# A two-layer graph kernel on eight cores: the last adjacency step written chunk by chunk, a new order of the row blocks, h_hi of tile 1 straight from x, h of tile 0 on ScalarE, products with a_hi first

## The chip, the cores and the metric

The kernel runs on all 8 cores of one Trainium2 chip (two dies, cores 0 to 3 and 4 to 7). Each core computes 416 of the 3327 output rows; no core waits for another. The metric is the device time of one execution in microseconds (us), that of the slowest core.

## The reference

```python
h = jnp.maximum(_layernorm(x, axis=-1), 0.0)              # x: 3327 x 512
x = x + (adj @ (h @ weight) + bias)                       # adj: 3327 x 3327, about 1% non-zero
h = jnp.maximum(_layernorm(x, axis=-1), 0.0)
x = x + aggregator_factor @ h                             # attention over the pairs where adj == 1.0
...
mask = (1.0 - aggregator_matrix).astype(bool)             # aggregator_matrix: adj of the layer
scores = jnp.where(mask[None], -jnp.inf, scores)
di = jnp.arange(n)
scores = scores.at[:, di, di].set(1e-07)
attn = jax.nn.softmax(scores, axis=2)
aggregator_factor = attn.sum(axis=0) / HEADS
```

The mask is `(1 - adj).astype(bool)`, so a pair counts only where adj is exactly 1.0. Where a core's rows of adj hold no such element, its factor matrix is the identity and the second layer is `x + h`. The kernel counts such elements and branches to a general path only where it finds one; the timed inputs take the short path.

## The kernel before

Each core computes `g = h.T @ adjT` first (a 512 x 416 product over 3328 nodes) and then `g.T @ weight`, so that the big product has the adjacency as its moving operand. To keep 32-bit accuracy with 16-bit products, every operand is split in two f16 parts: `h_hi + h_lo`, `a_hi + a_lo`, `g_hi + g_lo`, `w_hi + w_lo`, and three of the four cross products are formed.

**Adjacency steps.** The nodes are 26 tiles of 128, worked in 17 steps (`STEPS`: 8 steps of one tile, 9 of two). For each tile VectorE (DVE) takes the statistics of a row of x (`x_spread`, L419, then `x_variances`, L425), GpSimd (POOL) turns them into a scale and an offset (`scales`: L287, L289, L292, which signals `stat_done`), and ScalarE (ACT) writes the 32-bit h into PSUM (`make_h`, L360) and its f16 part (`h_high`, L372). DVE subtracts (`h_low`, L452). ACT also makes `a_hi` (`adj_high`, L381) and DVE `a_lo` (`adj_low`, L432). TensorE (PE) waits for `h_hi` and `a_lo` of the step, then forms for each of C = 4 chunks of 128 features the products h_hi x a_hi (L552) and h_hi x a_lo (L553), waits for `h_lo`, and forms h_lo x a_hi (L556): 12 matmuls of 416 columns for a tile, into four PSUM banks `g_acc[c]`.

Tile 0 is special: ACT makes `h_hi` directly from x (L390), and DVE makes the 32-bit h itself (`first_h`, L438) and its low part (`first_h_low`, L444).

**Order.** Every engine runs its own list in the order in which the code is written, and semaphores tie the lists together. On DVE `x_spread` and `x_variances` run some tiles ahead of `adj_low` and `h_low` (`LEAD = 3`). Spare time of ACT goes to `count_ones` (L351), which counts the elements above the limit in `CHUNKS` of adjT.

**Second stage.** After the last step ACT copies `g_hi` (L403) and DVE `g_lo` (L520) chunk by chunk, and PE multiplies them with the weight for the row blocks `BLOCKS` of the core: 0, 1, 2 of 128 rows and LAST of 32 rows, which is laid out as 4 parts of 32 partitions (L604) and joined by a small product with `same_row` (L612). Products are L587 and L588 (g_hi) and L593 (g_lo). For each block DVE adds the product to x + bias (`add_product`, L503), takes statistics (L509, L510), POOL makes `minus_mean` (L299) and the reciprocal deviation (L301), ACT the rectified h (L414), and DVE the output rows (`add_rows`, L515; L539 for LAST). SyncE (SP) issues the stores: LAST, 0, 1, 2. The first warm-up products (L561) multiply zeros.

Of the kernel before, what the change touches and what calls it, by code (L numbers as in the profile page):

```python
# [128 lines left out]
def own_rows(nc, dram, own, psum, stored, flag_made, ctx):  # L129

    with ExitStack() as buffers:
# [274 lines left out]
        def act_rows(act):  # L406
            act.wait_ge(act_counted, len(CHUNKS) - 2)
            nc.scalar.activation(sign[:, 0, 0:1], ones[:], ACT.Copy).then_inc(act_warm, 1)
            act.wait_ge(act_warm, 1)
            for b in range(LAST):  # L410
                if b + 1 < LAST:
                    count_ones(act, LATE_COUNTS[b + 1])
                act.wait_ge(mean_turned, len(STEPS) + b + 1)
                nc.scalar.activation(h2_acc[b], x1[:, b, :], ACT.Relu, bias=minus_mean[:, b:b + 1]).then_inc(h2_made, 1)  # L414

        def dve_tiles(dve):
# [19 lines left out]
            def first_h():  # L436
                dve.wait_ge(stat_done, 1)
                nc.vector.tensor_scalar(h32[0], x[:, 0, :], mv[:, 0, 0:1], line[:, 0, 0:1], ALU.subtract, ALU.mult  # L438
                                        ).then_inc(first_h_made, 1)

            def first_h_low():
                dve.wait_ge(h_hi_made, 1)
                dve.wait_ge(first_h_made, 1)
                nc.vector.scalar_tensor_tensor(out=h_lo[:, 0, :], in0=h32[0], scalar=0.0, in1=h_hi[:, 0, :],  # L444
# [695 lines left out]
```

## Time and profile before

| what | value |
|---|---|
| median of 3 runs | 83.95 us (83.74 to 84.13) |
| the profiled execution's own time | 83.88 us |
| its span on the slowest core (core 7) | 82.8 us |
| spans of the other cores | 80.9 to 81.8 us |
| mean granted TensorE clock | core 7 0.967, the others 0.970 to 0.984 |
| busy on core 7 | PE 86%, DVE 73%, ACT 73%, POOL 52% of the span |

The span is the time from a core's first instruction to its last. The profiled execution lasted 1.08 us longer than the span of its slowest core. Matmuls are pipelined: a row's duration runs from the issue to the modelled end, so what a matmul costs in a stream is the distance between two starts.

### The profile page before, as it was taken

To read this page: it belongs to the slowest core of one execution; us is meant where nothing else is said; L and a number is where in the kernel's file an instruction comes from. 1 tells how busy PE (TensorE), PEld (TensorE's weight loads), DVE (VectorE), ACT (ScalarE), POOL (GpSimd) and SP (SyncE) were. 2 spreads that over 40 slices of the span, in tenths; PEclk is the share of its full clock that TensorE was granted. 3 is DMA by queue.
4 is the path that set the end of the run, shared out by engine and by line. 5 is a ranking of instruction groups with operands and counts; after the bars stand their busy time and mean duration, and the time that the engine had idled before them with its cause. 6 is when DMAs were issued, how large, how long until landed. Compare 5 with 4: busy or idle time off the path is not lost.

```text
span 82.8 us, 1637 instructions; the slowest of 8 cores (80.9 to 82.8 us)
## 1 busy us (share of the span) xinstructions
PE 71.5 (86%) x416; PEld 37.2 (45%) x416; DVE 60.7 (73%) x123; ACT 60.6 (73%) x86; POOL 43.0 (52%) x88
## 2 busy tenths in 40 slices
PE   0997549999999999999999999999999999995000
PEld 0332224455555555555555555555555545541000
DVE  3154989989999999888888997969900084886950
ACT  0723099499999999999999999999990174888200
POOL 3641452877243453767978778779993000053300
PEclk9999995699999999999999999999999999999995
DMA  0899999999999999999999840000000000000137
GB/s 0 228 171 195 274 312 321 326 309 305 323 358 316 359 319 373 318 329 325 238 311 310 272 105 3 4 0 4 12 0 12 0 4 4 0 4 0 32 132 264
DMA packets 6439, 14.85 MB, mean 179 GB/s; under 512 B 788, under 2 KB 2580, under 8 KB 6292
## 3 DMA queue, kind: packets, MB, share of 16 engines
q1 hardware_dynamic: 6132, 14.41, 57.0%
q10 hardware_dynamic: 288, 0.24, 0.9%
q14 instruction: 14, 0.11, 0.5%
q8 instruction: 5, 0.08, 0.5%
HBM read 13.80 MB, written 0.85 MB: 177 GB/s over the span
## 4 chain that ended last, share of the span: by engine, by line
PE 77%; DMA 9%; DVE 3%; issue 3%; SPq 2%; ACT 2%; DVEq 0%; ACTq 0%
PE psum L552 22%; PE psum L553 22%; PE psum L556 22%; DMA adjT<-adjT_own 9%; PE psum L593 3%; PE psum L587 3%; PE psum L588 3%; DVE rows_out L515 2%; SPq L249 1%; PE psum L604 1%; ACT psum L360 1%; DVE bn L509 1%; DVE x_own L503 1%; ACT h_hi L372 1%; SPq L245 1%
## 5 line engine op out<-in xcount | busy, mean ns | idle before, releaser
L552 PE MATMUL psum<-a_hi,h_hi 128*128 128x416 f16 x104 | 35.9, 345 | 1.2 <-ACT h_hi L372 0.7
L553 PE MATMUL psum<-a_lo,h_hi 128*128 128x416 f16 x104 | 36.0, 347 | 0.0
L556 PE MATMUL psum<-a_hi,h_lo 128*128 128x416 f16 x104 | 21.6, 345 | 1.3 <-DVE h_lo L444 1.3
L419 DVE BATCH_NORM_STATS2 bn<-x 128x6 f32<-128x512 f32 x26 | 17.8, 686 | 2.9 <-DMA x<-x_own 2.9
L360 ACT ACTIVATE psum<-x,line 128x512 f32<-128x512 f32 x25 | 18.7, 772 | 1.2 <-POOL line L292 1.0
L452 DVE TENSOR_TENSOR h_lo<-psum,h_hi 128x1024 f16<-128x1024 f32 (+1 forms) x16 | 15.8, 986 | 3.7 <-ACT h_hi L372 3.7
L287 POOL TENSOR_SCALAR turn<-mv 128x2 f32<-128x2 f32 (+1 forms) x17 | 9.0, 527 | 15.8 <-DVE mv L425 15.6
L381 ACT ACTIVATE a_hi<-adjT 128x832 f16<-128x832 f32 (+1 forms) x17 | 12.3, 725 | 4.4 <-DMA adjT<-adjT_own 4.4
L552 PEld LDWEIGHTS psum<-a_hi,h_hi 128*128 128x128 f16 x104 | 10.3, 99 | 10.4 <-issue 2.7
L556 PEld LDWEIGHTS psum<-a_hi,h_lo 128*128 128x128 f16 x104 | 10.3, 100 | 10.2 <-issue 2.5
L432 DVE SCALAR_TENSOR_TENSOR a_lo<-adjT,a_hi 128x832 f16<-128x832 f32 (+1 forms) x17 | 14.3, 839 | 0.7 <-ACT a_hi L381 0.7
L372 ACT ACTIVATE h_hi<-psum 128x1024 f16<-128x1024 f32 (+1 forms) x16 | 13.4, 837 | 1.5
L553 PEld LDWEIGHTS psum<-a_lo,h_hi 128*128 128x128 f16 x104 | 10.3, 99 | 8.3 <-issue 0.6
L289 POOL TENSOR_TENSOR rstd<-mv,minus_half 128x2 f32<-128x2 f32 (+1 forms) x17 | 10.9, 644 | 1.4
L351 ACT ACTIVATE sign<-adjT,minus_limit 128x832 bf16<-128x832 f32 (+2 forms) x8 | 11.3, 1412 | 0.1
L299 POOL TENSOR_SCALAR minus_mean<-mv 128x1 f32<-128x1 f32 x3 | 0.6, 191 | 13.1 <-DVE mv L510 13.1
L561 PE MATMUL psum<-zeros 128*128 128x512 f16 x16 | 5.5, 521 | 1.9 <-DVE zeros L455 1.9
L520 DVE SCALAR_TENSOR_TENSOR g_lo<-psum,g_hi 128x416 f16<-128x416 f32 x4 | 2.1, 583 | 6.5 <-ACT g_hi L403 6.5
L425 DVE BATCH_NORM_AGGREGATE mv<-bn 128x2 f32<-128x12 f32 x26 | 4.1, 188 | 1.1
L292 POOL TENSOR_TENSOR line<-turn,rstd 128x4 f32<-128x4 f32 (+1 forms) x17 | 3.7, 216 | 2.4
L316 POOL TENSOR_TENSOR w_lo<-w_raw,w_hi 128x512 f16<-128x512 f32 x4 | 4.6, 1158 | 0.3
L403 ACT ACTIVATE g_hi<-psum 128x416 f16<-128x416 f32 x4 | 1.7, 524 | 3.9 <-PE psum L556 3.9
(60 smaller groups left out, 56.1 us busy)
## 6 DMA issues: line engine op xcount, KB each, us to landing
x<-x_own SPq DMA_DIRECT2D x9, 512.0 KB, 15.3
adjT<-adjT_own SPq DMA_DIRECT2D x9, 416.0 KB, 19.0
x<-x_own SPq DMA_DIRECT2D x7, 256.0 KB, 7.8
adjT<-adjT_own SPq DMA_DIRECT2D x7, 208.0 KB, 8.2
w_raw<-w SPq DMA_DIRECT2D x1, 1024.0 KB, 18.3
out<-rows_out SPq DMA_DIRECT2D x3, 256.0 KB, 2.9
bias<-b SPq DMA_DIRECT2D x1, 256.0 KB, 18.0
x<-x_own SPq DMA_DIRECT2D x1, 128.0 KB, 2.8
```

Source lines behind the costliest of these rows:

```text
L287: nc.gpsimd.tensor_scalar(turn[:, of, 1], mv[:, of, 0], -H_SCALE, 1.0, ALU.mult, ALU.mult).then_inc(mean_turned, 1)
L289: nc.gpsimd.tensor_tensor(rstd[:, of], mv[:, of, 1], minus_half[:, 0:n], ALU.pow).then_inc(rstd_done, 1)
L351: nc.scalar.activation(sign[:, 0:n, :], adjT[:, first:first + n, :], ACT.Sign, bias=minus_limit[:], accum_out=ones_seen[:, k:k + 1]).then_ ...
L360: nc.scalar.activation(h32[t % H_RING], x[:, t, :], ACT.Relu, bias=line[:, t, 1:2], scale=line[:, t, 0:1]).then_inc(h_made, 1)
L372: nc.scalar.activation(h_hi[:, slot:slot + n, :], psum[:, bank:bank + n, :], ACT.Copy).then_inc(h_hi_made, 1)
L381: nc.scalar.activation(a_hi[:, slot:slot + n, :], adjT[:, t:t + n, :], ACT.Copy, scale=ADJ_SCALE).then_inc(a_hi_made, 1)
L419: nc.vector.bn_stats(bn6[:, t, 0, :], x[:, t, :]).then_inc(spread_done, 1)
L432: nc.vector.scalar_tensor_tensor(out=a_lo[:, slot:slot + n, :], in0=adjT[:, t:t + n, :], scalar=ADJ_SCALE, in1=a_hi[:, slot:slot + n, :], ...
L452: nc.vector.tensor_tensor(h_lo[:, slot:slot + n, :], psum[:, bank:bank + n, :], h_hi[:, slot:slot + n, :], ALU.subtract).then_inc(h_lo_mad ...
L552: nc.tensor.matmul(g_acc[c], hi, a_hi[:, t % RING, :], start=(t == 0), stop=False)
L553: nc.tensor.matmul(g_acc[c], hi, a_lo[:, t % RING, :], start=False, stop=False)
L556: return nc.tensor.matmul(g_acc[c], h_lo[:, t % RING, c * P:(c + 1) * P], a_hi[:, t % RING, :], start=False, stop=(t == T - 1))
```

## The change

Six edits in one. (1) In the last adjacency step the products run chunk by chunk, so that `g_acc[0]` is finished after 6 matmuls. (2) The first row block takes its products in the order hi, hi, lo within each chunk. (3) The blocks' order on DVE and POOL is 0, 1, LAST, 2 instead of 0, LAST, 1, 2; the output rows of block 0 are formed early; the count chunk of 2 tiles is joined with that of 5; SP stores block 0, LAST, 1 and ACT issues the store of block 2. (4) `h_hi` of tile 1 is made directly from x too, and the 32-bit h of tiles 0 and 1 by ACT. (5) In a step of one tile DVE takes `x_variances` ahead of `h_low` instead of behind. (6) PE waits for `a_hi` and `h_hi`, forms all products with `a_hi`, then waits for `a_lo`.

```diff
-LATE_COUNTS = [(10, 9), (19, 2), (21, 5)]
+LATE_COUNTS = [(10, 9), (19, 7)]
+DIRECT = 2
-        ROW_ORDER = [0, LAST, *range(1, LAST)]
+        ROW_ORDER = [0, 1, LAST, 2]
...
         def sync_stores(sp):
+            store_block(sp, 0)
...
-            for b, (first, rows) in enumerate(BLOCKS[:-1]):
-                sp.wait_ge(rows_made[b], 1)
-                sp.dma_start(dram["out"][first:first + rows, :], rows_out[0:rows, b, :]).then_inc(stored[b], 16)
+            store_block(sp, 1)
...
+            def direct_h_high(t):
+                act.wait_ge(stat_done, t + 1)
+                nc.scalar.activation(h_hi[:, t, :], x[:, t, :], ACT.Relu, bias=line[:, t, 1:2],
+                                     scale=line[:, t, 0:1]).then_inc(h_hi_made, 1)
...
-            act.wait_ge(stat_done, 1)
-            nc.scalar.activation(h_hi[:, 0, :], x[:, 0, :], ACT.Relu, bias=line[:, 0, 1:2],
-                                 scale=line[:, 0, 0:1]).then_inc(h_hi_made, 1)
+            for t in range(DIRECT):
+                direct_h_high(t)
+                if t > 0:
+                    adj_high(t)
+                make_h(t)
...
             for b in range(LAST):
-                if b + 1 < LAST:
-                    count_ones(act, LATE_COUNTS[b + 1])
                 act.wait_ge(mean_turned, len(STEPS) + b + 1)
                 nc.scalar.activation(h2_acc[b], x1[:, b, :], ACT.Relu, bias=minus_mean[:, b:b + 1]).then_inc(h2_made, 1)
+                if b == 0:
+                    count_ones(act, LATE_COUNTS[1])
+            store_block(act, LAST - 1)
...
-            for s, (t, n) in enumerate(STEPS):
+            for s, (t, n) in enumerate(STEPS[:-1]):
+                pe.wait_ge(a_hi_made, s + 1)
                 pe.wait_ge(h_hi_made, s + 1)
+                for k in range(t, t + n):
+                    for c in range(C):
+                        times_high(k, c, a_hi)
                 pe.wait_ge(a_lo_made, s + 1)
...
+            t, n = STEPS[-1]
+            pe.wait_ge(h_hi_made, len(STEPS))
+            pe.wait_ge(a_lo_made, len(STEPS))
+            for c in range(C):
+                for k in range(t, t + n):
+                    times_high(k, c, a_hi)
+                    times_high(k, c, a_lo)
+                if c == 0:
+                    pe.wait_ge(h_lo_made, len(STEPS))
+                for k in range(t, t + n):
+                    mm = times_low(k, c)
+                mm.then_inc(g_done, 1)
```

**The start on DVE**, from the statistics of tile 0 to the second `a_lo` after it. `bn` and `mv` are the statistics (BN_STATS is `x_spread`, BN_AGGR `x_variances`). Before:

```order
L419 BN_STATS bn<-x 128x6 [waits x_in1]
L425 BN_AGGR mv<-bn 128x2 [waits spread_done]
L438 TENSOR_SCALAR psum<-x,mv,line 128x512 [waits stat_done]
L419 BN_STATS bn<-x 128x6 [waits x_in2]
L444 SCALAR_TENSOR_TENSOR h_lo<-psum,h_hi 128x512 [waits h_hi_made,first_h_made]
L425 BN_AGGR mv<-bn 128x2 [waits spread_done]
L432 SCALAR_TENSOR_TENSOR a_lo<-adjT,a_hi 128x416 [waits a_hi_made]
L419 BN_STATS bn<-x 128x6 [waits x_in3]
L452 TENSOR_TENSOR h_lo<-psum,h_hi 128x512 [waits h_hi_made,h_made]
```

The same stretch of DVE now:

```order
L431 BN_STATS bn<-x 128x6 [waits x_in1]
L437 BN_AGGR mv<-bn 128x2 [waits spread_done]
L453 TENSOR_TENSOR h_lo<-psum,h_hi 128x512 [waits h_hi_made,h_made]
L431 BN_STATS bn<-x 128x6 [waits x_in2]
L437 BN_AGGR mv<-bn 128x2 [waits spread_done]
L444 SCALAR_TENSOR_TENSOR a_lo<-adjT,a_hi 128x416 [waits a_hi_made]
L431 BN_STATS bn<-x 128x6 [waits x_in3]
L437 BN_AGGR mv<-bn 128x2 [waits spread_done]
L453 TENSOR_TENSOR h_lo<-psum,h_hi 128x512 [waits h_hi_made,h_made]
```

The 32-bit h of tile 0 left DVE, its `h_lo` stands directly behind the statistics of tile 1, and each single step now has BN_AGGR between BN_STATS and `h_lo`.

**The start on ACT**, from `a_hi` of tile 0 to that of tile 2 (L390 is `h_hi` of tile 0 before). Before:

```order
L381 ACTIVATE a_hi<-adjT 128x416
L390 ACTIVATE h_hi<-x,line 128x512
L381 ACTIVATE a_hi<-adjT 128x416
L360 ACTIVATE psum<-x,line 128x512
L372 ACTIVATE h_hi<-psum 128x512
L381 ACTIVATE a_hi<-adjT 128x416
```

Now (L390 is `adj_high`, L369 `direct_h_high`, L364 `make_h`):

```order
L390 ACTIVATE a_hi<-adjT 128x416 [waits adj_in0]
L369 ACTIVATE h_hi<-x,line 128x512 [waits stat_done]
L364 ACTIVATE psum<-x,line 128x512 [waits stat_done]
L369 ACTIVATE h_hi<-x,line 128x512 [waits stat_done]
L390 ACTIVATE a_hi<-adjT 128x416 [waits adj_in1]
L364 ACTIVATE psum<-x,line 128x512 [waits stat_done]
L390 ACTIVATE a_hi<-adjT 128x416 [waits adj_in2]
```

`a_hi` of tile 1 now stands behind `h_hi` of tile 1, and so behind the second `stat_done`.

**The end on DVE**, from the last `g_lo` to the flag (`link` waits are waits for DVE's own instruction before). Now:

```order
L523 SCALAR_TENSOR_TENSOR g_lo<-psum,g_hi 128x416 [waits g_hi_made] x4
L506 SCALAR_TENSOR_TENSOR x_own<-psum,x_own 128x512 [waits bias_added,product_done]
L529 SCALAR_TENSOR_TENSOR x_last<-psum,x_last 128x128 [waits last_done]
L518 SCALAR_TENSOR_TENSOR rows_out<-psum,rstd_own,x_own 128x512 [waits h2_made,rstd_done]
L506 SCALAR_TENSOR_TENSOR x_own<-psum,x_own 128x512 [waits product_done]
L539 BN_AGGR mv<-psum 128x2 [waits parts_joined]
L541 TENSOR_SCALAR h_last<-x_last,mv 128x128 [waits var_done]
L506 SCALAR_TENSOR_TENSOR x_own<-psum,x_own 128x512 [waits dve_link,product_done]
L544 TENSOR_REDUCE ones_of_row<-ones_seen 128x1 [waits act_counted]
L546 SCALAR_TENSOR_TENSOR rows_last<-h_last,rstd_own,x_last 128x128 [waits rstd_done]
L518 SCALAR_TENSOR_TENSOR rows_out<-psum,rstd_own,x_own 128x512 [waits h2_made,rstd_done] x2
```

(Statistics rows left out.) Before, `x_last` came first, and all three `rows_out` stood behind the reduction:

```order
L525 SCALAR_TENSOR_TENSOR x_last<-psum,x_last 128x128 [waits bias_added,last_done]
L503 SCALAR_TENSOR_TENSOR x_own<-psum,x_own 128x512 [waits product_done]
L534 BN_AGGR mv<-psum 128x2 [waits parts_joined]
L536 TENSOR_SCALAR h_last<-x_last,mv 128x128 [waits var_done]
L503 SCALAR_TENSOR_TENSOR x_own<-psum,x_own 128x512 [waits dve_link,product_done]
L539 SCALAR_TENSOR_TENSOR rows_last<-h_last,rstd_own,x_last 128x128 [waits rstd_done]
L503 SCALAR_TENSOR_TENSOR x_own<-psum,x_own 128x512 [waits product_done]
L543 TENSOR_REDUCE ones_of_row<-ones_seen 128x1 [waits act_counted]
L515 SCALAR_TENSOR_TENSOR rows_out<-psum,rstd_own,x_own 128x512 [waits h2_made,rstd_done] x3
```

One `rows_out` and its store moved ahead of block 1, and `rows_last` moved behind the third `x_own`.

## Rows read from the trace of the kernel before

**Rows 1.** Cores: span and mean granted clock of three of the eight

```profile
core 1: 81.4 us, clock 0.970
...
core 3: 81.8 us, clock 0.982
...
core 7: 82.8 us, clock 0.967
```

**Rows 2.** Chain that ended last, core 7: shares of the span by line

```profile
by line: PE psum L552 22.1%; PE psum L553 22.0%; PE psum L556 21.8%; DMA adjT<-adjT_own 8.7%; PE psum L593 3.3%; PE psum L587 3.1%; PE psum L588 3.1%; issue 2.7%; DVE rows_out L515 1.5%; SPq L249 1.0%; PE psum L604 0.9%; ACT psum L360 0.9%;
```

**Rows 3.** PE timeline, core 7, steps 0 to 3: start us, us, engine, line

```profile
7.92 0.34 PE L552 MATMUL psum<-a_hi,h_hi 128*128 128x416 f16 x1 [0.54 <-ACT h_hi L390]
...
10.83 0.86 PE L556 MATMUL psum<-a_hi,h_lo 128*128 128x416 f16 x4 [1.34 <-DVE h_lo L444]
...
12.36 0.34 PE L552 MATMUL psum<-a_hi,h_hi 128*128 128x416 f16 x1 [0.67 <-ACT h_hi L372]
...
18.26 0.34 PE L552 MATMUL psum<-a_hi,h_hi 128*128 128x416 f16 x1
```

**Rows 4.** Windows, core 7: busy PE, PEld, DVE, ACT, POOL, granted clock, DMA

```profile
14.00:16.00 2.00, 2.00 (x8) 0.80 (x7) 2.00 (x5) 0.98 (x2) 1.61 (x5) 0.50 1.04 321
```

**Rows 5.** Timeline, core 1: line of tile 1, first product of step 3

```profile
9.68 0.19 POOL L292 TENSOR_TENSOR line<-turn,rstd 128x2 f32<-128x2 f32 x1
...
16.55 0.34 PE L552 MATMUL psum<-a_hi,h_hi 128*128 128x416 f16 x1 [0.42 <-ACT h_hi L372]
```

**Rows 6.** Timeline of ACT, DVE and POOL, core 7, the start

```profile
6.85 0.81 ACT L390 ACTIVATE h_hi<-x,line 128x512 f16<-128x512 f32 x1 [0.89 <-POOL line L292]
...
8.58 0.21 DVE L425 BATCH_NORM_AGGREGATE mv<-bn 128x2 f32<-128x12 f32 x1
...
9.91 0.20 POOL L292 TENSOR_TENSOR line<-turn,rstd 128x2 f32<-128x2 f32 x1
10.01 0.67 DVE L444 SCALAR_TENSOR_TENSOR h_lo<-psum,h_hi 128x512 f16<-128x512 f32 x1
...
10.16 0.55 ACT L381 ACTIVATE a_hi<-adjT 128x416 f16<-128x416 f32 x1 [2.50 <-DMA adjT<-adjT_own]
...
11.48 0.60 ACT L372 ACTIVATE h_hi<-psum 128x512 f16<-128x512 f32 x1
```

**Rows 7.** DVE timeline, core 7, one whole single step

```profile
17.09 0.69 DVE L452 TENSOR_TENSOR h_lo<-psum,h_hi 128x512 f16<-128x512 f32 x1 [0.38 <-ACT h_hi L372]
17.70 0.20 DVE L425 BATCH_NORM_AGGREGATE mv<-bn 128x2 f32<-128x12 f32 x1
17.81 0.54 DVE L432 SCALAR_TENSOR_TENSOR a_lo<-adjT,a_hi 128x416 f16<-128x416 f32 x1
18.27 0.69 DVE L419 BATCH_NORM_STATS2 bn<-x 128x6 f32<-128x512 f32 x1
18.89 0.69 DVE L452 TENSOR_TENSOR h_lo<-psum,h_hi 128x512 f16<-128x512 f32 x1
```

**Rows 8.** Timeline, core 7, the end: product, statistics, rows, stores

```profile
66.79 0.38 PE L587 MATMUL psum<-w_hi,g_hi 128*128 128x512 f16 x1
...
75.86 0.69 DVE L503 SCALAR_TENSOR_TENSOR x_own<-psum,x_own 128x512 f32<-128x512 f32 x1 [0.54 <-PE psum L593]
...
77.45 0.21 DVE L510 BATCH_NORM_AGGREGATE mv<-bn 128x2 f32<-128x12 f32 x1
...
78.11 0.69 ACT L414 ACTIVATE psum<-x_own,minus_mean 128x512 f32<-128x512 f32 x1 [1.90 <-POOL minus_mean L299]
...
79.06 0.74 DVE rows_out L515
...
79.22 1.13 SPq L281 DMA_DIRECT2D out<-rows_out  x1
...
80.44 0.38 SPq L281 DMA_DIRECT2D out<-rows_out  x1
...
DMA to landing us min/median/max: 2.3/2.9/2.9
```

More of the change, by code:

```diff
@@ L272, in sync_loads, with store_block @@
                     [PART_ROWS, PART_COLS])).then_inc(last_in, 16)
+        def store_block(engine, b):
+            first, rows = BLOCKS[b]
+            engine.wait_ge(rows_made[b], 1)
+            engine.dma_start(dram["out"][first:first + rows, :], rows_out[0:rows, b, :]).then_inc(stored[b], 16)
         def sync_stores(sp):
+            store_block(sp, 0)
             first, rows = BLOCKS[-1]
@@ L434, in adj_low @@
                                                op1=ALU.subtract).then_inc(a_lo_made, 1)
[L436 to L444, printed above, removed]
-                                               op0=ALU.max, op1=ALU.subtract).then_inc(h_lo_made, 1)
             def h_low(s):
@@ L487, in dve_tiles @@
                     x_spread(t)
+                single = ahead[:1] if len(tiles) > 0 and STEPS[ahead[0]][1] == 1 else []
+                for q in single:
+                    x_variances(q)
                 h_low(s)
@@ L490, in dve_tiles @@
                     x_spread(t)
-                for q in ahead:
+                for q in ahead[len(single):]:
                     x_variances(q)
@@ L531, in dve_rows @@
                                     own_part[:], ALU.mult).then_inc(parts_spread, 1)
-            row_variances(0)
+            add_rows(0)
+            row_variances(1)
             dve.wait_ge(parts_joined, 1)
@@ L536, in dve_rows @@
             linked(nc.vector.tensor_scalar(h2_last[:], x1_last[:], mv[:, T + LAST, 0:1], 0.0, ALU.subtract, ALU.max))
-            row_variances(1)
+            row_variances(2)
+            dve.wait_ge(act_counted, len(CHUNKS))
+            nc.vector.tensor_reduce(ones_of_row[:], ones_seen[:], AX.X, ALU.add).then_inc(ones_summed, 1)
             dve.wait_ge(rstd_done, len(STEPS) + PLACE[LAST] + 1)
@@ L540, in dve_rows @@
                                            op0=ALU.mult, op1=ALU.add).then_inc(rows_made[LAST], 1)
-            row_variances(2)
-            dve.wait_ge(act_counted, len(CHUNKS))
-            nc.vector.tensor_reduce(ones_of_row[:], ones_seen[:], AX.X, ALU.add).then_inc(ones_summed, 1)
-            for b in range(LAST):
-                add_rows(b)
+            add_rows(1)
+            add_rows(2)
             dve.wait_ge(ones_total, 1)
@@ L549, in pe_products, with times_high @@
         def pe_products(pe):
-            def times_high(t, c):
-                hi = h_hi[:, t % RING, c * P:(c + 1) * P]
-                nc.tensor.matmul(g_acc[c], hi, a_hi[:, t % RING, :], start=(t == 0), stop=False)
-                nc.tensor.matmul(g_acc[c], hi, a_lo[:, t % RING, :], start=False, stop=False)
+            def times_high(t, c, a):
+                nc.tensor.matmul(g_acc[c], h_hi[:, t % RING, c * P:(c + 1) * P], a[:, t % RING, :],
+                                 start=(t == 0 and a is a_hi), stop=False)
             def times_low(t, c):
```

44 lines of the change are left out of this document (21 added, 23 removed).

## The prediction

> **What bounds the kernel now.** Read the cores first [rows 1]: core 7 ends last, 82.8 us, the next one (core 3) 81.8. The chain that ended last [rows 2] lies for two thirds of the span on the adjacency products, so a step that starts earlier ends the kernel earlier, one for one, as long as PE is never starved later. On core 7 step 3 starts at 18.26 and the first weight product at 66.79 [rows 3, 8]: 48.53 us for 23 tiles of 12 products, 0.176 us a product, 2.11 us a tile, without a gap. What is open to a change is therefore the time until step 3 starts, and the tail from the first weight product to the end, 82.8 - 66.79 = 16.0 us.
>
> In the start [rows 3] PE forms the 8 high products of step 0 from 7.92 to 9.33, waits 1.3 us for h_lo, forms 4 low ones from 10.83, and starts step 1 at 12.36. So from 9.33 to 12.36, 3.03 us, it had 4 products to do. Right behind that its granted clock fell: 0.50 from 14 to 16 us, with 8 products in 2 us where full clock does 11 [rows 4]. That is the 1.2 GHz level. Core 1 kept its clock and started step 3 at 16.55 [rows 5].
>
> How late would step 3 of core 7 be at full clock? On core 1 it starts 5.1 us after h_hi of tile 1 is done, by the chain h_lo, statistics, POOL, h, h_hi of tile 3 that the wait in its row names. On core 7 that h_hi ends at 12.08 [rows 6], so 17.2. The fallen clock cost 18.26 - 17.2 = 1.1 us, and made this core the last one.
>
> **The start, worked out on core 7.** The 32-bit h of tile 0 goes to ACT, behind h_hi(0), which ends at 7.66: about 7.57 to 8.38. DVE has finished the statistics of tile 1 at 8.79 and takes h_lo(0) directly, starting 0.11 after that BN_AGGR started: 8.69 to 9.38. PE takes it 0.15 later (10.68 to 10.83 in the rows [rows 3, 6]), at 9.53 instead of 10.83, a gap of 0.2, and is through step 0 at 10.23.
>
> Step 1 needs h_hi(1) and a_hi(1). The line of tile 1 is done at 10.11 [rows 6]; h_hi(1) from x is 10.20 to 11.01, a_hi(1) starts 0.09 before that ends and is 10.92 to 11.47 (its adjacency had landed at 10.1). PE starts 0.28 behind (as 12.08 to 12.36): 11.75 instead of 12.36. Instead of 3.03 us with 4 products in them, PE now has 2.42 us with 4.
>
> But a_lo(1) waits for a_hi(1), which stands behind h_hi(1): it starts at 11.58, where before it could start right behind an a_hi that ended at 10.71. From there DVE is the chain. Start to start [rows 7]: a_lo to BN_STATS 0.46, h_lo to the next 0.61, BN_AGGR to the next 0.11. BN_STATS to BN_AGGR, one waiting for the other, is 0.80 (two such links from 75.86 to 77.45 [rows 8]). So a_lo(1) to h_lo(2) is 2 x 0.46 + 3 x 0.80 + 0.61 + 3 x 0.11 = 4.26: h_lo(2) is 15.84 to 16.53, its low products start at 16.68, and step 3 starts 4 products later, at **17.38**, 7.27 us after the line of tile 1. PE starves about 0.6 us before h_lo(1) and 0.8 before h_lo(2). Against 18.26: 0.88 us earlier. Against the 17.2 of a full clock it would be 0.2 later; on core 1, whose line is done at 9.87 [rows 5], 17.14 against 16.55, 0.6 later. The edit is a loss on a core that kept its clock, and a gain on one that did not.
>
> From step 3 on a single step costs DVE 0.46 + 0.80 + 0.11 + 0.61 = 1.98 us (before 1.80, from 17.09 to 18.89 [rows 7]), under PE's 2.11. It holds, with 0.13 us to spare at h_lo(3), growing by 0.13 a step; the two-tile steps are unchanged. The order a_hi first, a_lo later costs nothing: the same 12 products, and the a_lo above is ready when its turn comes. It gains nothing on top either, as a_hi(1) is already counted as the start of step 1. Bounds for the start on core 7: -0.6 us if POOL or an ACT write hold DVE up by 0.3, -1.1 if BN_AGGR need not wait and 1.98 is 1.80.
>
> **The end, worked out from the first weight product (zero at 66.79).** The last step chunk by chunk finishes chunk 0 3.2 us earlier (18 products of 0.176), so g_hi and g_lo of chunks 0 to 2 are hidden under PE, and PE has 9 weight products ahead before it needs chunk 3. Before, it lost 0.1 us in waiting for g_lo. PE then runs 12 products, LAST, 12, the join, 12 without a stop. The product of block 2 was added from 9.07 (75.86) on [rows 8]. Now PE is through 0.1 earlier, 8.97, but DVE stands between: add of block 0 at 2.86, its BN_AGGR 4.45, the three small x_last instructions until 5.5, rows_out of block 0 not before 5.90 (ACT's h2 is ready 1.35 after the start of BN_AGGR: 77.45 to 78.80 [rows 8]), add of block 1 6.56, BN_AGGR 8.15, the joined one 8.27, h_last 8.67, add of block 2 **9.06**. So nothing is gained or lost up to there. BN_AGGR of block 2 is 10.65, h2 of block 2 ends 12.0, and the last rows_out runs 12.1 to 12.85. Before it ran 12.27 to 13.01: it waited behind the rows of blocks 0 and 1, of which block 0 is now done. 0.17 us.
>
> Then the store. Before, the rows were ready at 79.80, and SP, still issuing the store before (1.13 us), started the last one at 80.44 [rows 8]: 0.64 us late, and it landed 2.3 us later. Now ACT issues it at 12.95 on an otherwise empty list. From issue to landing the rows show 2.3 to 2.9, so it lands at 15.25 to 15.85 against 16.0: a gain of 0.15 to 0.75, I take **0.5**, nearer to the 2.3 because only one store of 256 KB is near it instead of two. The flag's reduction and the count of 7 tiles (done by about 8.6) lie beside this. The table load of ACT is done at about 4, before h2 of block 0 is asked for.
>
> A page's rule speaks against this term. The Trainium skill, "DMA: Bandwidth & Descriptors", section "Issuing engines are not separate DMA queues", says that starting DMAs from several engines only saves the sequencer's time to start them, usually small against the DMA. By "usually small" the tail would give 0.2 us and the sum 82.9; the row with 0.64 us of late start decides for the larger value here.
>
> **Sum.** Core 7: 82.8 - 0.88 - 0.5 = 81.4. Core 1: 81.4 + 0.6 - 0.5 = 81.5. Core 3, the second slowest, would be at 81.3 with the tail alone; a start as unlucky as core 1's would bring it to 81.9 and the time to 83.0, inside the range. The slowest core is then at about 81.5, 1.3 us below 82.8. The profiled execution took 83.88 with 82.8, so **82.6 us**; the median of the runs shown is 83.95, 0.07 above that execution, within their spread.
>
> **Rivals.** *The fall of the clock was in the profile alone.* Then the timed runs were set by cores like 1 and 3, where the start loses up to 0.6 and the tail gives 0.5: 81.8 goes to 81.5, 0.3 us, 83.65. For it: one core of eight fell. Against it: without the fall the time would have been near 81.8 + 1.08 = 82.9, and the three runs lie at 83.74 to 84.13. Chance 0.17.
>
> *The clock falls all the same.* PE's longest single wait grows, from 1.3 us to about 1.5 (10.23 to 11.75), and two shorter ones follow. If the clock halves for as long as on core 7 (some 3.5 us), PE loses up to 1.7 us of work, of which the waits before h_lo(1) and h_lo(2) take back 0.7 to 1.4: 83.0 to 84.3, centre 83.6. Against it: most of the idle time between 9.33 and the high products of step 1 is gone. The Trainium skill, "TensorE: Matmul & The Clock Gate", section "What's actually happening", says that the ratio is set by how busy PE has been recently. By that rule the fall itself fits the nearly idle stretch ahead of it, and a start with starved low products stays exposed. Chance 0.12.
>
> *Slower: DVE becomes the bound of the single steps.* The place is BN_AGGR between BN_STATS and h_lo. If a single step costs DVE more than PE's 2.11, each of steps 3 to 7 adds the excess; to end 0.5% above 83.95, at 84.4, it takes 1.8 us over 5 steps, a DVE step of 2.5 us instead of 1.98. For it: the spare at h_lo(3) is only 0.13. Against it: every piece of the 1.98 is in the rows. Chance 0.05 for such a size, 0.08 with smaller excesses on top of a fallen clock.
>
> The forecast itself has 0.63.
>
> **The numbers.** A measurement of this kernel can tell about 0.5%, 0.42 us, from no change. Faster by more (under 83.53): the forecast, and a third of the first two rivals, 0.73. Within: 0.19. Slower: 0.08. The range is 82.1 (start -1.1, tail -0.75) to 83.8, which takes in the first rival and most of the second. If the forecast's mechanism holds, its own range is 82.1 to 83.1.
>
> **What would show it.** Granted clock 1.00 from 12 to 16 us on every core; first low products 0.2 us behind the high ones; step 1 starting 1.6 us after the line of tile 1; h_lo(1) and h_lo(2) as releasers of PE with 0.6 and 0.8; step 3 starting 7.3 us after that line, and then no gap; last rows_out 12.1 us after the first weight product, ACT's store directly behind, and a tail of 15.5 instead of 16.0. Wrong would be a fallen clock on any core that ends last, gaps in steps 3 to 7, or a store that takes 3 us from ACT.

## The result and the profile after

| | before | after |
|---|---|---|
| median of 42 runs each | 83.48 us | 83.93 us |
| lowest | 82.59 us | 83.48 us |
| the profiled execution's own time | 83.88 us | 83.93 us |
| its slowest core | core 7, 82.8 us | core 2, 82.6 us |

The ratio of after to before is 1.0093, 95% interval 1.0071 to 1.0114: the change made the kernel 0.9% slower by the ratio and 0.5% by the medians (0.45 us), where 1.3 us less was forecast. The ratio leaves out disturbed runs, which in the kernel before are mostly those with one core 1.2 us or more above the median one (43 of the 46 left out among its 134 runs beside the experiments), and the medians leave out none.

Every run has the span of each core, so a time can be split into three: the median core's span, what the longest core lies above it, and what the time has beyond the longest span. The means of such parts (a few single runs above 86 us left out) are used from here on; the first row holds for the four groups of runs of the kernel before that stood beside the experiments.

| us | time | median core | longest core above it | beyond the spans |
|---|---|---|---|---|
| before | 83.41 to 83.50 | 81.40 to 81.51 | 0.90 to 1.01 | 1.04 to 1.05 |
| after | 83.98 | 82.07 | 0.66 | 1.26 |

So the median core got 0.6 slower, the longest core came 0.3 nearer to it, and 0.2 appeared where no instruction is.

The cores of after:

```profile
core 0: 81.8 us, clock 0.972
core 1: 81.8 us, clock 0.971
core 2: 82.6 us, clock 0.973
core 3: 82.2 us, clock 0.981
```

No core stands out now, as core 7 did in [rows 1], but cores 1 and 3 need 0.4 more than there. The stretch in which core 7's clock had fallen [rows 4], on core 2 of after (us; busy time and instructions of PE, weight loads, DVE, ACT, POOL; granted clock; DMA share; GB/s):

```profile
14.00:16.00 2.00, 1.98 (x12) 1.03 (x12) 1.79 (x5) 1.83 (x4) 1.32 (x4) 1.00 1.05 329
```

Twelve products at a clock of 1.00 where there were 8 at 0.50 (the number behind POOL's is the clock). TensorE's timeline of the same core, to be read against [rows 3]:

```profile
9.98 0.86 PE L559 MATMUL psum<-a_hi,h_lo 128*128 128x416 f16 x4
11.86 0.86 PE L555 MATMUL psum<-a_hi,h_hi 128*128 128x416 f16 x4 [1.02 <-ACT a_hi L390]
...
14.02 0.86 PE L559 MATMUL psum<-a_hi,h_lo 128*128 128x416 f16 x4 [0.59 <-DVE h_lo L453]
...
17.40 0.86 PE L559 MATMUL psum<-a_hi,h_lo 128*128 128x416 f16 x4 [1.11 <-DVE h_lo L453]
18.10 0.87 PE L555 MATMUL psum<-a_hi,h_hi 128*128 128x416 f16 x4
```

The low products of step 0 follow the high ones (9.22 plus 4 products), step 1 starts 1.6 us behind the line of tile 1 (10.26), and PE waits 0.59 and 1.11 for h_lo. Only the last wait is longer than the 0.8 forecast, and step 3 starts at 18.10, 7.84 behind that line instead of 7.27. The reason is in DVE's rows, behind POOL's for the line of tile 1 (the name in brackets is what ended the idle time; "issue" means that nothing the profile shows was waited for):

```profile
10.07 0.19 POOL L296 TENSOR_TENSOR line<-turn,rstd 128x2 f32<-128x2 f32 x1
...
11.71 0.59 DVE L444 SCALAR_TENSOR_TENSOR a_lo<-adjT,a_hi 128x416 f16<-128x416 f32 x1 [0.97 <-ACT a_hi L390]
12.22 0.69 DVE L431 BATCH_NORM_STATS2 bn<-x 128x6 f32<-128x512 f32 x1
...
15.98 0.21 DVE L437 BATCH_NORM_AGGREGATE mv<-bn 128x2 f32<-128x12 f32 x1
16.56 0.69 DVE L453 TENSOR_TENSOR h_lo<-psum,h_hi 128x512 f16<-128x512 f32 x1 [0.37 <-issue]
...
18.63 0.69 DVE L453 TENSOR_TENSOR h_lo<-psum,h_hi 128x512 f16<-128x512 f32 x1
```

h_lo of tile 2 starts 0.58 behind BN_AGGR, where later steps have 0.17; h_hi of tile 2 had been ready since 14.12. The stop is on all eight cores, 0.37 or 0.38 us each, though on two of them the profile puts it down to h_hi. A single step then takes 2.07 us (16.56 to 18.63) against 1.80 in [rows 7].

The end, DVE and the two issues of stores, against [rows 8] (the first weight product starts at 66.63 here):

```profile
74.86 0.21 DVE L513 BATCH_NORM_AGGREGATE mv<-bn 128x2 f32<-128x12 f32 x1
75.34 0.30 DVE L539 BATCH_NORM_AGGREGATE mv<-psum 128x2 f32<-128x30 f32 x1 [0.28 <-issue]
...
76.21 0.69 DVE L506 SCALAR_TENSOR_TENSOR x_own<-psum,x_own 128x512 f32<-128x512 f32 x1 [0.17 <-DVE h_last L541]
...
79.26 0.38 SPq L277 DMA_DIRECT2D out<-rows_out  x1
79.37 0.75 DVE L518 SCALAR_TENSOR_TENSOR rows_out<-psum,rstd_own,x_own 128x512 f32<-128x512 f32 x1 [0.34 <-ACT psum L423]
...
80.20 0.35 ACTq L277 DMA_DIRECT2D out<-rows_out  x1
```

A second stop of the same kind stands ahead of the joined BN_AGGR. The two BN_AGGR start 0.48 apart, and 0.13 apart where the stop is absent (below), so it costs 0.35. The product of block 2 is added 9.58 behind the first weight product (forecast 9.06), the last rows_out starts at 12.74 (12.1), and the tail is 82.6 - 66.63 = 16.0 us, as before.

### The profile page after: what moved, and what is told of

It is laid out like the page before. It is cut to its first block, busy times and chain, and to the rows that moved or that the text cites. A ratio compares the mean times of both kernels' runs of the same rounds, so it can differ in the third digit from the quotient of the medians.

```text
span 82.6 us, 1650 instructions; the slowest of 8 cores (81.4 to 82.6 us)
## 1 busy us (share of the span) xinstructions
PE 70.4 (85%) x416; PEld 36.5 (44%) x416; DVE 60.6 (73%) x122; ACT 61.5 (74%) x85; POOL 42.7 (52%) x88
## 4 chain that ended last, share of the span: by engine, by line
PE 63%; DVE 12%; issue 8%; DMA 7%; ACT 2%; POOL 2%; SPq 1%; DVEq 1%; POOLq 0%; ACTq 0%
PE psum L555 39%; PE psum L559 21%; DMA x<-x_own 7%; DVE bn L431 3%; DVE bn L512 3%; DVE x_own L506 3%; ACT psum L423 2%; PE psum L601 1%; PE psum L599 1%; PE psum L598 1%; DVE h_lo L453 1%; DVE mv L513 1%; POOL rstd L293 1%; ACT a_hi L390 1%; POOL minus_mean L303 1%
## 5 line engine op out<-in xcount | busy, mean ns | idle before, releaser
L555 PE MATMUL psum<-a_hi,h_hi 128*128 128x416 f16 x104 | 22.2, 339 | 1.8 <-ACT a_hi L390 1.0
L555 PE MATMUL psum<-a_lo,h_hi 128*128 128x416 f16 x104 | 22.2, 339 | 0.0
L364 ACT ACTIVATE psum<-x,line 128x512 f32<-128x512 f32 x26 | 19.5, 771 | 2.4 <-POOL line L296 2.3
L453 DVE TENSOR_TENSOR h_lo<-psum,h_hi 128x1024 f16<-128x1024 f32 (+1 forms) x17 | 16.5, 968 | 4.0 <-ACT h_hi L381 3.5
L381 ACT ACTIVATE h_hi<-psum 128x1024 f16<-128x1024 f32 (+1 forms) x15 | 12.8, 853 | 1.4
L390 ACT ACTIVATE a_hi<-adjT 128x832 f16<-128x832 f32 (+1 forms) x17 | 12.3, 723 | 1.6 <-DMA adjT<-adjT_own 1.6
L303 POOL TENSOR_SCALAR minus_mean<-mv 128x1 f32<-128x1 f32 x3 | 0.6, 210 | 12.1 <-DVE mv L513 12.1
L340 POOL TENSOR_TENSOR x_own<-x,bias 128x512 f32<-128x512 f32 x3 | 4.6, 1557 | 0.0
```

Source lines behind the costliest of these rows:

```text
L364: nc.scalar.activation(h32[t % H_RING], x[:, t, :], ACT.Relu, bias=line[:, t, 1:2], scale=line[:, t, 0:1]).then_inc(h_made, 1)
L381: nc.scalar.activation(h_hi[:, slot:slot + n, :], psum[:, bank:bank + n, :], ACT.Copy).then_inc(h_hi_made, 1)
L390: nc.scalar.activation(a_hi[:, slot:slot + n, :], adjT[:, t:t + n, :], ACT.Copy, scale=ADJ_SCALE).then_inc(a_hi_made, 1)
L453: nc.vector.tensor_tensor(h_lo[:, slot:slot + n, :], psum[:, bank:bank + n, :], h_hi[:, slot:slot + n, :], ALU.subtract).then_inc(h_lo_mad ...
L555: nc.tensor.matmul(g_acc[c], h_hi[:, t % RING, c * P:(c + 1) * P], a[:, t % RING, :], start=(t == 0 and a is a_hi), stop=False)
```

## The experiments

All were timed in five rounds beside the kernel before. Edits are numbered as in the section on the change. "Fallen" counts the runs in which the longest core lay 1.2 us or more above the median one.

| version | median, us | ratio to before | mean of the median core | beyond the spans | fallen |
|---|---|---|---|---|---|
| before, four groups | 83.30 to 83.53 | 1 | 81.40 to 81.51 | 1.05 | 54 of 134 |
| after | 83.93 | 1.0093 (1.0071 to 1.0114) | 82.07 | 1.26 | 6 of 44 |
| start_only (4, 5, 6) | 83.87 | 1.0101 (1.0063 to 1.0138) | 82.16 | 1.04 | 0 of 12 |
| end_only (1, 2, 3) | 83.61 | 1.0040 (0.9988 to 1.0091) | 80.92 | 1.34 | 7 of 12 |
| adj_first | 83.06 | 1.0005 (0.9973 to 1.0038) | 81.37 | 1.27 | 0 of 12 |
| store_act | 83.74 | 1.0035 (0.9988 to 1.0082) | 81.60 | 1.06 | 4 of 12 |
| adj_first_pad2 | 82.92 | 0.9968 (0.9931 to 1.0005) | 81.07 | 1.30 | 0 of 12 |
| variances_early (5) | 83.68 | 1.0020 (0.9976 to 1.0065) | 81.92 | 1.05 | 1 of 12 |
| direct_two (4) | 83.72 | 1.0013 (0.9960 to 1.0065) | 81.80 | 1.05 | 5 of 12 |
| hi_first (6) | 83.07 | 0.9976 (0.9937 to 1.0016) | 81.30 | 1.05 | 4 of 13 |
| adj_first_pad4 | 82.72 | 0.9940 (0.9903 to 0.9978) | 80.88 | 1.29 | 0 of 12 |
| after_pad4 | 83.23 | 1.0018 (0.9974 to 1.0063) | 81.20 | 1.24 | 2 of 12 |
| adj_first_late_var | 82.91 | 1.0005 (0.9973 to 1.0036) | 81.23 | 1.32 | 0 of 12 |
| end_hi_first (1, 2, 3, 6) | 82.52 | 0.9932 (0.9892 to 0.9972) | 80.79 | 1.32 | 2 of 12 |
| chunks_only (1) | 83.46 | 0.9999 (0.9954 to 1.0044) | 81.43 | 1.09 | 4 of 12 |
| rows_only (2, 3) | 82.87 | 0.9943 (0.9900 to 0.9986) | 81.02 | 1.30 | 2 of 12 |
| end_hi_first_sp | 83.38 | 0.9937 (0.9888 to 0.9986) | 80.88 | 1.26 | 6 of 12 |
| late_var_pad4 | 82.50 | 0.9893 (0.9841 to 0.9946) | 80.83 | 1.27 | 0 of 6 |

Since the ratio leaves most falls of the kernel before out, a version without falls looks better by its median: adj_first has 83.06 against 83.45 in its group, 0.5% less, at a ratio of 1.0005.

The theory going in was that the start of after costs every core, because a_lo of tile 1 is late, and that the fall of the clock had been real; the rival was that the loss lay in the end.

**start_only** is the kernel before with edits 4, 5 and 6, **end_only** with 1, 2 and 3.

> The kernel before with the three edits of the start alone (h_hi of tile 1 and the 32-bit h of tile 0 on ScalarE, statistics of a single tile ahead of h_lo, a_hi products first); the end is that of before. Theory A (the start lost the time: VectorE is the chain from a_lo of tile 1 on, and that a_lo now waits for an a_hi behind h_hi of tile 1): 0.5 to 0.8 us slower than before, step 3 about 7.8 us after the line of tile 1, as in the changed kernel. Theory B (the end lost it): within 0.2 us of before. Theory C (each half lost half): 0.3 to 0.4 slower.

> The kernel before with the edits of the last step and the end alone; the start is that of before. Theory A (the start lost the time, and the end gained nothing because the last rows are made 0.5 us later and stored at once): within 0.2 us of before, tail from the first weight product 16.0 us. Theory B (the end lost it): 0.5 to 0.8 us slower. My prediction's tail would give 0.5 faster.

The start alone lost all of it: median core 0.75 longer, and not one run with a core 1.2 above it. The end alone made the median core 0.5 shorter, but 0.3 of it came back beyond the spans, and the falls stayed.

**adj_first** is the changed kernel with ScalarE's order turned round for tile 1:

```diff
             for t in range(DIRECT):
-                direct_h_high(t)
                 if t > 0:
                     adj_high(t)
+                direct_h_high(t)
                 make_h(t)
```

> The changed kernel with one exchange: ScalarE makes a_hi of tile 1 ahead of h_hi of tile 1 instead of behind. Theory A (late a_lo of tile 1 is the cause): a_lo of tile 1 starts 0.6 to 0.9 us earlier, PE starts step 1 at the same time, step 3 starts 0.5 to 0.8 earlier, 83.2 to 83.4 us, level with before or below. Rival A2 (the single steps are too long on VectorE, wherever they start: BN_AGGR waiting for BN_STATS, and a stop of 0.4 us ahead of h_lo of tile 2): at most 0.2 us faster than the changed kernel, 83.7 to 83.9.

Two lines swapped take 0.7 off the median core (82.07 to 81.37) and 0.85 off the time. DVE on its core 0:

```profile
10.79 0.62 DVE L444 SCALAR_TENSOR_TENSOR a_lo<-adjT,a_hi 128x416 f16<-128x416 f32 x1 [0.17 <-ACT a_hi L390]
...
15.67 0.69 DVE L453 TENSOR_TENSOR h_lo<-psum,h_hi 128x512 f16<-128x512 f32 x1 [0.38 <-issue]
```

a_lo of tile 1 now waits 0.17 for a_hi instead of 0.97. The stop at h_lo of tile 2 is still there.

**store_act** is the kernel before with `store_block(act, LAST - 1)` for block 2 and nothing else.

> The kernel before with one edit: the store of row block 2 is issued by ScalarE instead of SyncE. If the late issue on SyncE (0.64 us after the rows are made) is on the path: 0.4 to 0.6 us faster than before, tail 15.5 us. If the landing is set by the data in flight or by the flag and the branch behind it: 0 to 0.1 faster.

No gain: median core 81.60 against 81.40 in its group. What the store's own late issue seemed to promise does not come. On its core 0 ScalarE issues the store 0.07 behind the last rows (76.04 and 2.07):

```profile
76.04 2.07 DVE L518 SCALAR_TENSOR_TENSOR rows_out<-psum,rstd_own,x_own 128x512 f32<-128x512 f32 x3
...
78.18 0.36 ACTq L417 DMA_DIRECT2D out<-rows_out  x1
```

The span of this core ends at 81.8, 3.6 behind that issue (3.0 to 3.6 on the eight cores), where core 7 of the kernel before needed 2.4 (80.44 to 82.8): what the earlier issue wins is lost again behind it.

**The two stops.** If a stop belongs to a place in DVE's list of instructions and not to an operation, shifting the list must move it. adj_first_pad2 and adj_first_pad4 are adj_first, after_pad4 is the changed kernel, each with two or four tiny operations in DVE's idle time before the first statistics:

```diff
+            for k in range(4):
+                nc.vector.memset(pad[:, k:k + 1], 0.0)
             x_spread(0)
```

> The changed kernel with a_hi of tile 1 ahead of h_hi of tile 1 on ScalarE, plus two memsets of one column each of a new scratch tile on VectorE at 2.6 us, in its free time before the first BN_STATS. Nothing else moves. If VectorE's two stops without a releaser (0.38 us ahead of the h_lo product of tile 2, 0.28 us ahead of the BN_AGGR of the joined rows) hang on where those instructions stand in VectorE's stream, which the changed start made about two instructions shorter by then, the pad makes them vanish or move to other instructions, and with both gone the time is 0.3 to 0.7 us below that of the version without the pad: 82.4 to 82.8. If they belong to the instructions themselves (what they wait for, or the two operations ahead of them), both stay at 0.38 and 0.28 and the time stays near 83.05.

> As the version with a_hi of tile 1 first and two memsets ahead, but with four memsets. Counting VectorE's instructions with its semaphore waits, the stop at 15 to 16 us came between the 58th and the 60th in each kernel: ahead of the h_lo product of tile 2 without a pad, and with two instructions more (by two memsets, or by VectorE's own h of tile 0 kept) inside the BN_AGGR just ahead of it, which then starts 1.20 behind its BN_STATS instead of 0.79. With four more the place lies behind the a_lo operation of tile 2 (0.57 us long) and ahead of the BN_STATS, so a fetch of 0.4 us would be hidden by a_lo: BN_AGGR 0.79 behind BN_STATS, h_lo of tile 2 0.4 us earlier, low products of step 2 at a gap of 0.4 to 0.6 instead of 0.9, median span 80.7 to 80.9 instead of 81.1, time 82.4 to 82.7. If the stop has nothing to do with the place in the stream, it stays at one of the two operations and the time at 82.9.

> The changed kernel as it is, plus four memsets of one column each of a new scratch tile on VectorE at 2.6 us. If the two stops without a releaser (0.38 at the h_lo product of tile 2, 0.28 at the BN_AGGR of the joined rows) are the place in VectorE's stream, both vanish and nothing else changes: 83.9 less 0.3 to 0.7, so 83.2 to 83.6, about the time of the kernel before. What remains above the forecast of 82.6 is then the late a_lo of tile 1. If the stops were a property of the new order itself, 83.9.

DVE with two more instructions (core 1):

```profile
14.15 0.69 DVE L432 BATCH_NORM_STATS2 bn<-x 128x6 f32<-128x512 f32 x1
15.35 0.21 DVE L438 BATCH_NORM_AGGREGATE mv<-bn 128x2 f32<-128x12 f32 x1 [0.51 <-DVE bn L432]
15.52 0.69 DVE L454 TENSOR_TENSOR h_lo<-psum,h_hi 128x512 f16<-128x512 f32 x1
```

and with four (core 1):

```profile
13.23 0.57 DVE L445 SCALAR_TENSOR_TENSOR a_lo<-adjT,a_hi 128x416 f16<-128x416 f32 x1
14.08 0.69 DVE L432 BATCH_NORM_STATS2 bn<-x 128x6 f32<-128x512 f32 x1 [0.28 <-issue]
14.87 0.21 DVE L438 BATCH_NORM_AGGREGATE mv<-bn 128x2 f32<-128x12 f32 x1
15.04 0.69 DVE L454 TENSOR_TENSOR h_lo<-psum,h_hi 128x512 f16<-128x512 f32 x1
```

The stop went to the operation ahead each time, which the longer list had put into the same place. With two it hides behind a name: BN_AGGR starts 1.20 behind its BN_STATS instead of 0.79, and the profile puts the wait down to DVE itself. With four it follows a_lo, and part of it is hidden while a_lo runs (0.28; 0.18 to 0.39 on five other cores). In DVE's list, semaphore waits counted, counted from 0, the place is each time among numbers 58 to 60. The second stop is gone in all three. after_pad4, end of core 4:

```profile
74.79 0.21 DVE L516 BATCH_NORM_AGGREGATE mv<-bn 128x2 f32<-128x12 f32 x1
74.92 0.27 DVE L542 BATCH_NORM_AGGREGATE mv<-psum 128x2 f32<-128x30 f32 x1
```

0.13 between the two BN_AGGR instead of 0.48, on all eight cores, as in end_only and rows_only, whose DVE list is two instructions longer than that of after by the start of before. Four idle memsets took 0.7 us off the time of the changed kernel (83.93 to 83.23) and 0.9 off its median core (82.07 to 81.20; the two stops make 0.76 in the rows), and brought it level with the kernel before. The kernel before has the same place in its list, but right behind a BN_STATS of 0.69 us whose end nobody waits for, so it shows nothing there.

**The start's edits one by one** on the kernel before: variances_early is edit 5, direct_two edit 4, hi_first edit 6.

> The kernel before with one edit of VectorE's order alone: the BN_AGGR of tile 3 (and of the later single tiles) ahead of the h_lo of the step instead of behind it. By the prediction this brings the line of tile 3 about 0.6 us earlier and step 3 starts at 16.2 to 16.4 on a core with full clock (16.55 before on core 1): median span 81.0 to 81.2, time 83.0 to 83.4, with the fallen clock of a core in about half the runs still there, since the products' order around steps 1 and 2 is that of before. The rival is that the h_lo product of step 2, which now stands behind one more BN_AGGR, comes later by 0.2 to 0.6 and TensorE waits for it instead: no gain or 0.3 us lost. A stop of 0.38 us without a releaser ahead of that product would say that this edit alone brings it in.

> The kernel before with the h edits alone: h_hi of tile 1 straight from x on ScalarE ahead of a_hi of tile 1, 32-bit h of tile 0 on ScalarE, VectorE's own h of tile 0 gone. VectorE's order and TensorE's order of high products stay. If the loss of the new start is a_hi of tile 1 standing behind h_hi of tile 1 on ScalarE (a_lo of tile 1 at 11.7 instead of 10.8 on VectorE, and all behind it), this alone costs 0.7 us or more: median span 82.1 to 82.5, time 83.9 to 84.3, step 3 at 0.6 to 1.0 behind that of before. If instead the loss is that of the other two edits (BN_AGGR ahead of h_lo, a_hi products first), the span stays at 81.4 and the time at 83.4.

> The kernel before with TensorE's order alone: the four a_hi products of a step before its four a_lo products, with a wait for a_hi alone ahead of them. The a_hi products of step 1 start some 0.5 us earlier and step 1 ends when it did, since h_lo of tile 1 ends it in both. So 0 with a bound of 0.2 either way: time 83.2 to 83.6. What it tells beside that: whether the products being spread over the waits is what keeps the clock of a core from falling. If so, no run has a core more than 1.0 us above the median core, and the mean time comes out 0.3 to 0.5 below that of before; if the clock still falls in about half the runs, the order of products is not what removed the fall.

Edit 5 alone costs the median core 0.4, where a gain was expected. Its core 1 shows both reasons, the exposed stop and the longer step:

```profile
14.07 0.69 DVE L419 BATCH_NORM_STATS2 bn<-x 128x6 f32<-128x512 f32 x1 [0.46 <-DMA x<-x_own]
15.27 0.21 DVE L425 BATCH_NORM_AGGREGATE mv<-bn 128x2 f32<-128x12 f32 x1 [0.51 <-DVE bn L419]
15.44 0.69 DVE L452 TENSOR_TENSOR h_lo<-psum,h_hi 128x512 f16<-128x512 f32 x1
...
17.51 0.69 DVE L452 TENSOR_TENSOR h_lo<-psum,h_hi 128x512 f16<-128x512 f32 x1
```

The stop is the 1.20 from BN_STATS to BN_AGGR, and the step takes 2.07 (15.44 to 17.51).

Edit 4 alone costs 0.3, less than expected, with a_lo of tile 1 at 11.37 and TensorE waiting for it:

```profile
12.11 0.34 PE L548 MATMUL psum<-a_hi,h_hi 128*128 128x416 f16 x1 [1.81 <-DVE a_lo L440]
```

Edit 6 alone gives 0.1 to 0.2, inside its interval. It does not keep the clock up. On core 6 of its profile PE waited 2.70 us for h_lo of tile 0, and its clock then fell:

```profile
11.67 0.86 PE L555 MATMUL psum<-a_hi,h_lo 128*128 128x416 f16 x4 [2.70 <-DVE h_lo L444]
...
13.90 1.59 PE L551 MATMUL psum<-a_lo,h_hi 128*128 128x416 f16 x4
```

```profile
12.00:14.00 2.00, 1.87 (x9) 0.78 (x7) 2.00 (x5) 1.74 (x3) 0.89 (x3) 0.70 1.02 311
14.00:16.00 2.00, 2.00 (x8) 0.83 (x7) 2.00 (x6) 1.15 (x3) 1.44 (x4) 0.50 1.02 334
```

The three by themselves come to 0.4 + 0.3 - 0.2 = 0.5 on the median core, and start_only to 0.75; no run assigns the rest.

**adj_first_late_var** is adj_first without edit 5 (`x_variances` behind `h_low` again).

> The changed kernel with a_hi of tile 1 ahead of h_hi of tile 1 and with the BN_AGGR of single tiles back behind the h_lo product (the edit of VectorE's order undone). On VectorE a single step then takes 1.80 us again instead of 2.07, and the place of the stop falls behind the h_lo product of tile 2, hidden by it. Against that the BN_AGGR of tile 3 comes behind that product, so the line of tile 3 is late by 0.6 us and step 3 waits for h_hi of tile 3 as in the kernel before. If the BN_AGGR ahead of h_lo is a loss on its own (its version alone had a span 0.4 longer than before), this version is 0.2 to 0.4 below the one with it: 82.6 to 82.9. If the early line of tile 3 is worth more than that, 83.2 to 83.4. The stop at the BN_AGGR of the joined rows stays (the stream is as short there as in the changed kernel).

0.14 below adj_first in the median core, with the same ratio (1.0005) and nearly the same interval: these runs do not tell the two apart.

**end_hi_first, chunks_only, rows_only, end_hi_first_sp** take the end apart. The last is end_hi_first with SyncE issuing the store of block 2.

> The kernel before with the end's edits (last step by chunks, new order of rows and stores) and TensorE's a_hi products first, without the direct h of two tiles and without the early BN_AGGR. From the parts by themselves: the end shortened the span by 0.35 and lengthened what lies outside it by 0.3, and the a_hi products first took 0.2: 83.0 to 83.2 where the kernel before has 83.3 to 83.45, with a core of fallen clock 1.2 us or more above the median core still in a third of the runs. If the parts do not add, 83.4 or more.

> The kernel before with the last step of the first product chunk by chunk and nothing else. Its g_hi and g_lo come in steps of 1.05 us while TensorE still works on the later chunks. If the order of the rows behind it stays as before, block 0 waits for g_lo of all and the join of the split block sits where it was; by the prediction this edit feeds the other one and is worth 0.2 or less by itself: median span 81.2 to 81.5, time 83.2 to 83.5, time outside the span 1.05. If it brings most of the 0.35 to 0.7 us of span that all the end's edits brought, span 80.9 to 81.1.

> The kernel before with the new second-stage order, the row operations on VectorE in their new order and the store of block 2 from ScalarE, but the last step of the first product as before. The first weight products must then wait for g_lo of each chunk in turn behind the last low products, so block 0 is done 1 us or so later than with the chunks: span no shorter than 81.3, time 83.3 to 83.8. The 0.3 us outside the spans (time less the longest span 1.35 instead of 1.05) comes with this edit if it belongs to the new order of rows or stores, and not if it belongs to the chunks.

> The version that was fastest so far (end's edits and a_hi products first, 82.5), with the store of block 2 issued by SyncE instead of ScalarE. The product's rows_out of block 2 is ready at the same time; SyncE is free by then (its store of block 1 takes 0.4 us and ends at about the same time), so the store leaves at most 0.1 us later. If ScalarE's store is what adds 0.3 us outside the span, time less the longest span falls from 1.33 to 1.05 and the time to 82.2 to 82.4; otherwise it stays at 82.5 to 82.6.

The last step by chunks is worth nothing (ratio 0.9999). Edits 2 and 3 together are worth all of the end's gain, 0.4 to 0.5 in the median core, and carry all of the 0.25 to 0.3 beyond the spans. The expectation for rows_only was wrong: it was the better part, not the dependent one. end_hi_first (82.52) came out below the 83.0 to 83.2 expected. TensorE on its core 1:

```profile
63.57 1.57 PE L561 MATMUL psum<-a_hi,h_lo 128*128 128x416 f16 x8
64.98 0.38 PE L597 MATMUL psum<-w_hi,g_hi 128*128 128x512 f16 x1
65.19 0.38 PE L598 MATMUL psum<-w_lo,g_hi 128*128 128x512 f16 x1
65.54 0.38 PE L600 MATMUL psum<-w_hi,g_lo 128*128 128x512 f16 x1
```

The low products of the last step already come chunk by chunk, so g_hi and g_lo of the first chunk are ready when PE is, and the wait for g_lo costs 0.14 us once. The chunks had nothing left to win. With SyncE issuing the last store, 1.26 stays beyond the spans: ScalarE's store is not its cause. What it is stays open.

Where the gain inside the span lies can be read from the rows. From the first weight product to the end of the last rows_out, and from there to the end of the span, on the eight cores of each profiled execution:

| version | last rows ready, us | from there to the end, us |
|---|---|---|
| before | 13.01 to 13.02 | 2.9 to 3.3 |
| store_act | 13.01 to 13.02 | 3.0 to 3.7 |
| rows_only | 13.22 to 13.24 | 2.4 to 2.8 |
| end_hi_first_sp | 13.10 to 13.11 | 2.4 to 2.7 |
| after | 13.49 to 13.50 | 2.4 to 2.7 |
| after_pad4 | 13.10 to 13.12 | 2.4 to 2.7 |

With the new rows the span ends about 0.5 sooner behind the last rows, whichever engine issues their store; with the old ones it does not, even when ScalarE issues it at once. In after the rows are ready 0.5 later than before, and that takes the gain back.

**late_var_pad4** is adj_first_late_var with the four memsets.

> The changed kernel with a_hi of tile 1 ahead of h_hi of tile 1, the BN_AGGR of single tiles behind h_lo again, and four memsets of one column on VectorE at 2.6 us. Against the version without the memsets (82.9, median span 81.2) the stop of 0.28 ahead of the BN_AGGR of the joined rows goes, and with it 0.3 of the tail: median span 80.9, time 82.6, no core with a fallen clock. If the stop's 0.3 is not on the path that ends last, 82.9.

The fastest version: 82.50 beside 83.42 of the kernel before in the same group, ratio 0.9893 (0.9841 to 0.9946), from six runs.

## Why the prediction was wrong, point by point

*The base of the sum.* This step failed first. It started from one execution in which core 7's clock had fallen, and called the rival that the fall is rarely there 0.17. The fall is real (of the runs with a core 1.2 above the median one, 51 of 54 show 0.970 or less on that core), but it stands in 54 of 134 runs of the kernel before; in the other 80 no core stands out, and on 18 of their longest cores the clock was that low. Its 0.88 us could be won in two fifths of the runs at most. The median of the three runs shown (83.95) was high too: 42 runs gave 83.48. And the sum let the kernel end with cores 1 and 7 at 81.5, close to the others: the spread among cores stood at nothing in it, and measured 0.66. Against 82.6 the mean time of after, 83.98, is 0.6 of median core (82.07 against 81.5), 0.66 of spread and 0.2 beyond the spans.

*The fall goes.* This step held. With edits 4 and 6 together six versions had no core 1.2 above the median in 66 runs, and after and after_pad4 had 8 in 56, with a low clock (0.970 or less) on that core in 2; with either edit missing it was 1 to 7 in 12 or 13. What TensorE did ahead of the fall (2.70 us without work in hi_first, 4 products in 3.03 us before) agrees with the Trainium skill, "TensorE: Matmul & The Clock Gate", section "What's actually happening", by which recent activity of PE decides.

*The start on a core with full clock.* The prediction had the loss, 0.6 us on core 1, and did not make it the sum. start_only lost 0.75. The working itself held: line of tile 1 to a_lo(1) was forecast at 1.47 and took 1.45; h_lo(2) to step 3 was 1.54 in both. The chain from a_lo(1) to h_lo(2) was forecast at 4.26 and took 4.85: 0.4 is the stop, for which the sum had no term, the rest BN_AGGR to the next at 0.17 and 0.13 instead of 0.11, and a_lo to the next at 0.51 and 0.48 instead of 0.46. The late a_lo was the avoidable part: adj_first removes it with two lines swapped.

*A single step on DVE.* Forecast 1.98, measured 2.07, under PE's 2.11: it held, as the forecast said. But 1.80 had been a reserve: after a late h_lo the old order catches up 0.3 us a step, the new one 0.04.

*The end.* This step failed too. Forecast 0.5: late issue 0.64 and rows_out 0.17. Measured on the median core: 0.5 in end_only, but 0.1 in after (82.16 in start_only, 82.07 in after), and 0.2 to 0.3 appear beyond the spans in every version with the new rows. The forecast let the last rows be ready at 12.85; they were ready at 13.5, and at 13.1 without the second stop (after_pad4), still not before the 13.02 of the kernel before. What follows them, 2.4 to 2.7, is as long as forecast (2.3 to 2.9), but it is not the early issue that makes it short: store_act has that alone and gains nothing. By the rule that I weighed and set aside (the Trainium skill, "DMA: Bandwidth & Descriptors", section "Issuing engines are not separate DMA queues"), issuing engines only save the starting time, and store_act agrees with it. The gain comes with edits 2 and 3 (rows_only); that it is rows_out of block 0 and its store no longer standing in front of the last ones is my reading, which no run separates further. The chunks were misread as well: the low products of the last step came chunk by chunk already, so that `g_acc[0]` is finished 12 products earlier and not 18, and it gains nothing (chunks_only).

*The sum again, from the parts measured:* median core +0.6, longest core 0.3 nearer, beyond the spans +0.2: 0.5 more, and the medians say 83.93 - 83.48 = 0.45.

## What to carry to other kernels

Before a profile's slowest core becomes the base of a sum, look at how many of the timed runs it stands for, and forecast the median core and the spread above it as well. When an edit moves an operation behind its own producer on the same engine, it removes the cover that the long operation gave to whatever comes next in the list, and to the engine's own stops. When a wait has no releaser and stands at the same operation on all cores, shift the instruction list by a few idle instructions before explaining it by the data.

## What the hardware showed beyond expectation

VectorE stopped 0.37 to 0.41 us at one place of its instruction list and, in the three versions with the new start, the new rows and no idle instructions added, 0.35 at a second (0.28 of it idle), on all eight cores. The stop is exposed when the engine's earlier work has drained (behind a waited-for BN_STATS, or behind a BN_AGGR, which holds up the next operation by 0.12 us only), and nothing of it shows behind a long operation. Shifting the list moves or removes both stops; what the engine does there was not tried. The Trainium skill, "Runtime: NRT & Kernel Launch", section "Instruction fetch mechanics", says that a sequencer's instructions arrive in blocks of 256 and that crossing a boundary is mostly hidden. The two places are 1797 instructions apart in the changed kernel's list as it is laid out, of which 1621 are the general path, which the timed runs jump over; 7 blocks are 1792, so the distance fits the rule to within 5. If a crossing is the cause, it costs up to 0.4 us where nothing hides it. The jump over the general path is not enough by itself for the second stop: after_pad4 has the jump and not the stop.

The time beyond the longest span is 1.04 to 1.09 us for every version with the old order of rows and 1.24 to 1.34 for every one with the new order, which no profile of a core can show.
